# A four-bit feed-forward layer taken into the next batch's attention, tile by tile, on one core

## Chip, cores and metric

One core of a Trainium2 chip. The metric is the device time of one execution in microseconds, the median of 3 runs of the kernel before: 2186.32 us (2185.05 to 2187.38).

## What is computed

Four batches of 1024 rows by 128 columns go through two blocks. The first is a gated retention layer and a layer of small experts. The second, where the change lies, is an attention layer with 16 heads of width 64 and a feed-forward layer whose inputs and weights are rounded to four bits in blocks of 16:

```python
def fp4_quant_dequant(x):
    xb = x.reshape(shape[:-1] + (shape[-1] // BLOCK, BLOCK))
    scale = jnp.maximum(jnp.max(jnp.abs(xb), axis=-1, keepdims=True) / 6.0, 1e-12)
    xn = xb / scale
    idx = jnp.searchsorted(_MID, jnp.abs(xn))
    return (_GRID[idx] * jnp.sign(xn) * scale).reshape(shape)

gate = fp4_linear(x, w_gate)      # 128 -> 352, both sides rounded
up = fp4_linear(x, w_up)          # 128 -> 352
y = fp4_linear(silu(gate) * up, w_down)   # 352 -> 128
```

Around each layer there is a normalisation, a scale and shift from the condition vector, and a gated addition to x. All of this layer is in f32, and batches do not depend on each other.

## The kernel before

A batch is 8 tiles of 128 rows (`TB` = 8), in two groups of four (`NG` = 2, `GT` = 4). The 16 heads go in 8 pairs (`AP` = 8). The four engines each run a list written by hand, with semaphores between them; there is no planner.

**Attention.** `attention_batch(b, first, next_b)` exists once per engine; `batches` (L540) calls it for batch 0, in a loop for batches 1 and 2, and for batch 3. Inside, `pairs_of_batch` (L547) runs pair 0, a loop of three rounds with two pairs each, and the last pair. One pair has 8 steps, one for each query tile, and step i handles i+1 key tiles. On PE, `pair` (L1355) issues in a step: the scores of step i for both heads (`scores_of`, L1314, banks 0 to 3), the transposes of the probabilities of step i-1 (`turn_probs`, L1351, banks 4 and 5) with the values product of step i-2 between its two heads (`values_of`, L1329), and in steps 0 to 3 the projections of the next pair (`project_next`, banks 1 and 3). DVE finds the masked maximum of each head (`masked_max`, L1670) and copies head 1's transposes out (`take_turned`, L515). ACT takes the exponentials (L940), copies head 0's transposes (L513) and the finished values (`take_y`, L927). The scores of the next step go into the same banks, so PE waits for the maxima of the step before. Values of tiles 0 to 3 are collected in bank 6 and those of tiles 4 to 7 in bank 7. Steps carry over: the last transposes and values of a pair come in steps 0 and 1 of the next one.

The inverse sums are turned on PE (`turn_inverses`), written to memory and read back spread over the partitions (SP), and POOL multiplies them into the values (`scale_values`, L767). In the last pair DVE also normalises the next batch in steps 3 and 4 (`norm_group`, L324), and PE projects the next batch's first pair. Then the output projection (L1412) sums the 8 pairs into banks 0 and 1, DVE adds the result to x (`update_group`, L476, L478) and takes new statistics.

**Feed-forward.** All four batches run after the last batch of attention, in a tail. POOL normalises and modulates a batch's rows (`feed_rows`, L788). DVE rounds them (`quantise`, L461 to L470: nine instructions, each of which waits for the one before). PE turns them (L1436), multiplies by gate and up (L1445, L1446), ACT takes the tanh (L1001), DVE forms the gated product (L1743, L1746) and rounds a group of four tiles at once (1408 columns), PE turns that (L1456), ACT copies it (L1007, L1008), and PE multiplies by the down weights (L1464). The tail loops over batches with two half-batch rounds each, `quantise_hidden` (L1749) being the longest piece of each round. The weights are rounded by DVE between the last pair and the last update, and turned by PE at the start of the tail (L1423, L1426).

## Time and profile before

| | |
|---|---|
| median of 3 runs | 2186.32 us |
| the profiled execution, device time | 2179.38 us |
| its span in the trace | 2177.1 us |
| busy: PE, DVE, ACT, POOL | 84%, 57%, 49%, 13% of the span |
| end of batch 0's, 1's, 2's and 3's output projection | 1055.9, 1359.5, 1668.7, 1966.9 us |
| output projection of one batch, 128 instructions on PE in a row | 14.46 us |
| tail (feed-forward of four batches) | 1970 to 2177.1 us |
| mean granted TensorE clock | 0.935 |

The trace gives each engine's instructions with their start, length and what ended an idle time before them. PE's waits matter where PE is busy nearly all the time (attention); in the tail DVE's list matters. A merged row like "x4" is four instructions in a run; an f32 product is two instructions.

### The profile page before, as it was taken

Reading aid. Unit: us, or ns where it says so; the run is one execution under the profiler, and the core shown is the slowest. Engines: PE = TensorE matmul, PEld = TensorE weight load, DVE = VectorE, ACT = ScalarE, POOL = GpSimd, SP = SyncE. Lnnn points to the kernel's source line nnn. Section 1 sums busy time; section 2 is a strip of 40 time slices with the busy share of each in tenths; the row PEclk is TensorE's granted clock in tenths of the full one; section 3 lists DMA queues with packets and bytes.
Section 4 is the critical chain, followed back from the end, with each engine's and each line's share of the span. In section 5 each row is a group of like instructions: output and inputs, shape, how many; then the busy total and the mean of one; then the engine's idle time right before and its main releaser. Section 6 shows DMA issues by size and latency. Waiting matters only on the chain.

```text
span 2177.1 us, 41452 instructions
## 1 busy us (share of the span) xinstructions
PE 1838.9 (84%) x13185; PEld 1113.0 (51%) x13185; DVE 1242.7 (57%) x2775; ACT 1059.6 (49%) x2194; POOL 284.5 (13%) x283
## 2 busy tenths in 40 slices
PE   5888731998988899999999999899998999995444
PEld 3555521222222266666666667566666666664333
DVE  5777795233332455556455554555564555567996
ACT  3333111777766555556356564465653655551111
POOL 3444432000000000000200000000000000002220
PEclk9999755999999899999999999999999999997777
DMA  3000089788877000101001101010010010110000
GB/s 105 1 0 0 21 122 156 91 98 94 98 82 77 31 15 15 27 14 28 14 17 26 27 14 29 2 28 20 20 28 15 15 28 13 27 24 5 10 10 15
DMA packets 78128, 79.43 MB, mean 36 GB/s; under 512 B 4949, under 2 KB 58710, under 8 KB 77895
## 3 DMA queue, kind: packets, MB, share of 16 engines
q1 hardware_dynamic: 78023, 78.08, 22.9%
q8 instruction: 60, 0.98, 0.2%
q14 instruction: 45, 0.37, 0.1%
HBM read 70.06 MB, written 7.60 MB: 36 GB/s over the span
## 4 chain that ended last, share of the span: by engine, by line
PE 56%; DVE 14%; DMA 11%; issue 11%; ACT 3%; POOL 2%; SPq 2%; DVEq 0%; ACTq 0%; POOLq 0%; PEldq 0%
PE banks L1351 14%; PE banks L1314 13%; PE banks L1329 12%; DMA arena<-wT_dram 9%; PE banks L1271 5%; PE banks L1274 3%; PE banks L1412 2%; ACT arena L940 2%; PE banks L1191 2%; SPq L611 1%; PE banks L1182 1%; DMA parts_dram<-arena 1%; DVE arena L535 1%; POOL arena L744 1%; PE banks L1214 1%
## 5 line engine op out<-in xcount | busy, mean ns | idle before, releaser
L1670 DVE CUSTOM_DVE_ANT_0 arena<-banks,mod_rows 128x640 f32<-128x640 f32 (+7 forms) x512 | 368.4, 755 | 228.8 <-PE banks L1314 219.3
L940 ACT ACTIVATE arena<-arena 128x640 f32<-128x640 f32 (+7 forms) x512 | 391.9, 769 | 68.5 <-DVE arena L1670 65.6
L1351 PE MATMUL banks<-const,arena 128*128 128x128 f32 x2304 | 363.6, 285 | 6.9 <-ACT arena L940 4.3
L1314 PE MATMUL banks<-arena 64*128 64x512 f32 (+3 forms) x1536 | 323.5, 518 | 37.5 <-DVE arena L535 24.3
L513 ACT ACTIVATE arena<-banks 128x512 f32<-128x512 f32 (+3 forms) x384 | 174.4, 489 | 357.4 <-PE banks L1351 357.4
L1351 PEld LDWEIGHTS banks<-const,arena 128*128 128x128 f32 x2304 | 245.8, 141 | 165.4 <-issue 147.6
L1329 PE MATMUL banks<-arena 128*64 128x128 f32 x4608 | 308.1, 278 | 2.5 <-DVE arena L515 2.2
L515 DVE COPY arena<-banks 128x512 f32<-128x512 f32 (+3 forms) x384 | 202.2, 555 | 179.1 <-PE banks L1351 176.6
L901 ACT ACTIVATE arena<-banks 128x1024 f32<-128x1024 f32 x256 | 247.3, 1023 | 58.9 <-PE banks L1182 56.3
L1329 PEld LDWEIGHTS banks<-arena 128*64 128x64 f32 x4608 | 246.5, 136 | 44.2 <-issue 41.3
L1629 DVE SCALAR_TENSOR_TENSOR arena<-banks,const,arena 128x512 f32 (+1 forms) x128 | 95.3, 750 | 237.8 <-PE banks L1191 190.5
L1314 PEld LDWEIGHTS banks<-arena 64*128 64x128 f32 x1536 | 142.2, 186 | 166.9 <-issue 139.9
L767 POOL TENSOR_TENSOR arena<-arena,mod_rows 128x512 f32<-128x512 f32 x64 | 80.1, 1274 | 1068.4 <-DMA mod_rows<-inv_dram 1068.4
L1182 PE MATMUL banks<-arena 99*128 (+1 forms) x512 | 148.4, 391 | 20.0 <-ACT arena L901 14.0
L1191 PE MATMUL banks<-arena 128*32 128x512 f32 x1024 | 137.3, 608 | 15.8 <-DVE arena L1629 15.4
L1271 PE MATMUL banks<-arena 128*128 128x512 f32 x256 | 126.2, 619 | 3.6 <-ACT arena L927 1.8
L1182 PEld LDWEIGHTS banks<-arena 99*128 99x128 bf16 x512 | 32.5, 98 | 170.9 <-ACT arena L901 84.8
L535 DVE COPY arena<-banks 128x512 f32<-128x512 f32 x96 | 66.4, 692 | 92.2 <-PE banks L1271 80.7
L940 ACT ACTIVATION_READ_ACCUMULATOR arena<-arena 128x1 f32 x512 | 97.9, 191 | 0.0
L1456 PE MATMUL banks<-const,arena 128*128 128x128 f32 (+1 forms) x96 | 23.4, 393 | 85.1 <-DVEq L1754 85.1
L533 ACT ACTIVATE arena<-banks 128x512 f32<-128x512 f32 x96 | 56.6, 590 | 75.5 <-PE banks L1271 70.8
L1152 PE MATMUL banks<-const,arena 128*128 128x128 f32 x32 | 8.6, 434 | 71.2 <-POOL arena L444 71.2
(171 smaller groups left out, 2022.7 us busy)
## 6 DMA issues: line engine op xcount, KB each, us to landing
arena<-wT_dram SPq DMA_DIRECT2D x64, 512.0 KB, 22.5
mod_rows<-inv_dram SPq DMA_DIRECT2D x64, 256.0 KB, 4.1
arena<-in_qkv SPq DMA_DIRECT2D x34, 192.0 KB, 3.9
arena<-parts_dram SPq DMA_DIRECT2D x48, 128.0 KB, 5.4
parts_dram<-arena SPq DMA_DIRECT2D x8, 384.0 KB, 8.5
x<-in_x SPq DMA_DIRECT2D x4, 512.0 KB, 8.6
wT_dram<-arena SPq DMA_DIRECT2D x8, 256.0 KB, 4.5
out<-x SPq DMA_DIRECT2D x8, 256.0 KB, 2.3
```

The costliest lines, as they stand in the source:

```text
L513: eng.activation(to, frm, ACT.Copy).then_inc(a["t0_sb"], 1)
L515: eng.tensor_copy(to, frm).then_inc(a["t1_sb"], 1)
L901: act.activation(hidden[:, u, :], banks[:, 2 * (u % 2):2 * (u % 2) + 2, :].rearrange("p n t -> p (n t)"), ACT.Gelu).then_inc(e["gelu"], 1)
L940: act.activation(row, row, ACT.Exp, bias=neg_max[:, u:u + 1], scale=-1.0, accum_out=denom[:, parity, u:u + 1]).then_inc(a["exp"], 1)
L1182: last = pe.matmul(bank(2 * (u % 2) + n), w1_stack[0:KST, pair * P:(pair + 1) * P], stack_flat[0:KST, ds(cj, 1), :].rearrange("k o t -> k ...
L1191: last = pe.matmul(bank(4 + half)[32 * n:32 * n + 32, :], w2_pairs[:, 4 * half + n, :], hidden[:, 2 * half + n // 2, n % 2 * GW:(n % 2 + 1 ...
L1271: last = pe.matmul(bank(to), w_qkv[:, parity, which, :], hT[:, g, :], start=True, stop=True)
L1314: last = pe.matmul(bank(2 * hh + at // GW)[:, 0:w], q_pair[head, parity, i * P:(i + 1) * P], k_pair[head, parity, at:at + w], start=True, ...
L1329: last = pe.matmul(bank(6 + i // GT)[hh * AD:(hh + 1) * AD, i % GT * P:(i % GT + 1) * P], v_pair[:, parity, kk, hh * AD:(hh + 1) * AD], pr ...
L1351: last = pe.transpose(bank(turn_bank(i, hh, q))[:, kk % GT * P:(kk % GT + 1) * P], probs[:, 2 * (i % 2) + hh, kk * P:(kk + 1) * P], ident)
L1629: dve.scalar_tensor_tensor(out=slot, in0=bank(4 + half), scalar=cst("b2")[:, half:half + 1], in1=slot, op0=ALU.add, op1=ALU.mult).then_inc ...
L1670: dve.tensor_tensor_reduce(out=probs[:, 2 * (step % 2) + hh, 0:w], in0=banks[:, 2 * hh:2 * hh + 2, :].rearrange("p n t -> p (n t)")[:, 0:w ...
```

## The change

The feed-forward layer of batches 0, 1 and 2 leaves the tail. Batch b-1's eight tiles run inside the attention of batch b: tile 0 to 6 in pairs 1 to 7, tile 7 between the eight pieces of the output projection. The tail keeps batch 3 alone. One tile has five places on PE in a pair: turn the rounded rows (end of step 0), gate (end of step 1), up (step 2), turn the rounded hidden rows (step 6), down (step 7). On ACT: copy the turned rows (step 0), tanh (1), two copies of the turned hidden rows (7). On DVE: the gated product (2), the hidden product and three steps of rounding (3), three more (4), the last three (5), three steps of rounding the rows of the next tile (6), the other six, and the addition to x (7). Rows are rounded tile by tile in 128 columns and hidden rows in 352, in pieces of the split-up `quantise`.

All this uses one bank, 7. So the values of a pair all pass through bank 6: tiles 4 to 7 may start only after ACT has copied tiles 0 to 3 away, and the next pair's tile 0 only after the second copy. The normalised rows of the next batch are turned in bank 7 and not 6, after a wait for tile 6's addition. The weights are rounded and turned after batch 0 (banks 4, 5 and 7), not after batch 3. POOL feeds the rows of batches 1 and 2 right after their statistics; those of batch 3 stay last. SP stores a batch's output in one transfer of 512 KB after the next batch's attention. Not shown in the diff: the splitting of `quantise`, the ACT helpers of the same names, SP's list, the tail cut to one batch (same functions), and new buffers.

```diff
...
-        NORM_BANKS = (6, 0)
+        NORM_BANKS = (7, 0)
+        FFN_BANK = 7
+        WEIGHT_BANKS = (4, 5, 7)
...
-            pair(AP * b, 0, 0, False, 0)
+            pair(AP * b, 0, 0, False, 0, None)
             with eng.Fori(0, AP // 2 - 1) as i:
-                pair(AP * b + 2 * i + 1, 2 * i + 1, 1, True, i + 1)
-                pair(AP * b + 2 * i + 2, 2 * i + 2, 0, True, i + 1)
-            pair(AP * b + AP - 1, AP - 1, 1, True, None)
+                pair(AP * b + 2 * i + 1, 2 * i + 1, 1, True, i + 1, 2 * i)
+                pair(AP * b + 2 * i + 2, 2 * i + 2, 0, True, i + 1, 2 * i + 1)
+            pair(AP * b + AP - 1, AP - 1, 1, True, None, AP - 2)
...
-                pool.wait_ge(f["rows_q"], ONE + NG * b)
+                pool.wait_ge(h["rows_step"], ONE + QUANT_STEPS * TB * b)
...
                 rstd_of_batch(pool, 3, b)
-            with pool.Fori(1, B) as b:
                 feed_rows(b)
...
-                    act.activation(yT[:, ds(p, 1), half * GW:(half + 1) * GW].rearrange("p o t -> p (o t)"), bank(6 + half),
+                    act.activation(yT[:, ds(p, 1), half * GW:(half + 1) * GW].rearrange("p o t -> p (o t)"), bank(6),
...
+                        if tile is not None and not first:
+                            m = TB * (b - 1) + tile
+                            if step == 0:
+                                take_rows_tile(m)
+                            if step == 1:
+                                tanh_tile(m)
+                            if step == 7:
+                                take_hidden_tile(m)
...
+                def take_hidden_tile(m):
+                    act.wait_ge(h["hT"], ONE + m + 1)
+                    act.wait_ge(h["out"], ONE + m)
+                    act.activation(t_quantT[:, 0:2, :], bank(FFN_BANK)[:, 0:2 * P].rearrange("p (c n) -> p c n", c=2), ACT.Copy).then_inc(h["hT_sb"], 1)
+                    act.activation(t_quantT[0:FC[2], 2, :], bank(FFN_BANK)[0:FC[2], 2 * P:3 * P], ACT.Copy).then_inc(h["hT_sb"], 1)
...
                         pe.wait_ge(a["v_sb"], ONE + 2 * n + 2)
+                        pe.wait_ge(a["y"], ONE + 2 * n)
                     if i == GT:
-                        pe.wait_ge(a["y"], ONE + 2 * n)
+                        pe.wait_ge(a["y"], ONE + 2 * n + 1)
...
-                            last = pe.matmul(bank(6 + i // GT)[hh * AD:(hh + 1) * AD, i % GT * P:(i % GT + 1) * P],
+                            last = pe.matmul(bank(6)[hh * AD:(hh + 1) * AD, i % GT * P:(i % GT + 1) * P],
...
+                        if tile is not None and not first:
+                            m = TB * (b - 1) + tile
+                            if step == 0:
+                                turn_rows_tile(m)
+                            if step == 1:
+                                gate_tile(m)
+                            if step == 2:
+                                up_tile(m)
+                            if step == 6:
+                                turn_hidden_tile(m)
+                            if step == 7:
+                                down_tile(m)
...
-                            pe.wait_ge(a["y"], ONE + 2 * n + 1)
+                            if not first:
+                                pe.wait_ge(h["delta"], ONE + TB * b - 1)
...
+                def turn_rows_tile(m):
+                    pe.wait_ge(h["rows_step"], ONE + QUANT_STEPS * (m + 1))
+                    pe.wait_ge(h["delta"], ONE + m)
+                    pe.transpose(bank(FFN_BANK)[:, 0:P], t_rows, ident).then_inc(h["rowsT"], 1)
+
+                def gate_tile(m):
+                    pe.wait_ge(h["rowsT_sb"], ONE + m + 1)
+                    pe.matmul(bank(FFN_BANK)[:, 0:FI], t_rowsT, gateT[:, 0:FI], start=True, stop=True).then_inc(h["gate"], 1)
+
+                def up_tile(m):
+                    pe.wait_ge(h["gated"], ONE + m + 1)
+                    pe.matmul(bank(FFN_BANK)[:, 0:FI], t_rowsT, upT[:, 0:FI], start=True, stop=True).then_inc(h["up"], 1)
+
+                def turn_hidden_tile(m):
+                    pe.wait_ge(h["hidden_step"], ONE + HIDDEN_STEPS * (m + 1))
+                    for c in range(3):
+                        last = pe.transpose(bank(FFN_BANK)[0:FC[c], c * P:(c + 1) * P], t_quant[:, c * P:c * P + FC[c]], ident)
+                    last.then_inc(h["hT"], 1)
+
+                def down_tile(m):
+                    pe.wait_ge(h["hT_sb"], ONE + 2 * m + 2)
+                    for c in range(3):
+                        last = pe.matmul(bank(FFN_BANK)[:, 0:D], t_quantT[0:FC[c], c, :], downT[0:FC[c], c, :],
+                                         start=(c == 0), stop=(c == 2))
+                    last.then_inc(h["out"], 1)
...
+                if not first:
+                    m = TB * b - 1
+                    if next_b is not None:
+                        pe.wait_ge(a["v_sb"], ONE + 2 * AP * next_b + 2)
+                    turn_rows_tile(m)
                 for p in range(AP):
+                    if not first:
+                        if p == 1:
+                            gate_tile(m)
+                        if p == 2:
+                            up_tile(m)
+                        if p == 6:
+                            turn_hidden_tile(m)
+                        if p == 7:
+                            down_tile(m)
                     pe.wait_ge(a["scaled"], ONE + 2 * AP * b + 2 * p + 2)
...
+                        if tile is not None and not first:
+                            m = TB * (b - 1) + tile
+                            if step == 2:
+                                gate_tile(m)
+                            if step == 3:
+                                hidden_tile(m)
+                            if step == 4:
+                                quantise_magic(dve, hidden_chain, t_hidden, FI)
+                            if step == 5:
+                                quantise_hidden_tile(m)
+                        if not first:
+                            if step == 6:
+                                scale_rows_tile(TB * (b - 1) + p, p)
+                            if step == 7:
+                                quantise_rows_tile(TB * (b - 1) + p, p)
+                        if tile is not None and not first and step == 7:
+                            update_tile(m, tile)
...
+                def hidden_tile(m):
+                    dve.wait_ge(h["up"], ONE + m + 1)
+                    hidden_chain.at(ONE + HIDDEN_STEPS * m)
+                    hidden_chain.link(dve.scalar_tensor_tensor(out=t_hidden, in0=t_gated, scalar=0.5, in1=bank(FFN_BANK)[:, 0:FI],
+                                                               op0=ALU.mult, op1=ALU.mult))
+                    quantise_scale(dve, hidden_chain, t_hidden, FI)
+
+                def quantise_hidden_tile(m):
+                    dve.wait_ge(h["hT"], ONE + m)
+                    quantise_round(dve, hidden_chain, t_quant, FI)
...
+                def scale_rows_tile(m, t):
+                    dve.wait_ge(f["rows"], ONE + NG * b)
+                    apart(dve)
+                    row_chain.at(ONE + QUANT_STEPS * m)
+                    quantise_scale(dve, row_chain, rows_tile(t), D)
+
+                def quantise_rows_tile(m, t):
+                    apart(dve)
+                    quantise_magic(dve, row_chain, rows_tile(t), D)
+                    dve.wait_ge(h["rowsT"], ONE + m)
+                    quantise_round(dve, row_chain, t_rows, D)
+                    apart(dve)
+
+                def update_tile(m, t):
+                    dve.wait_ge(h["out"], ONE + m + 1)
+                    apart(dve)
+                    gates = mod_rows[:, ds(B + b - 1, 1), 3, :].rearrange("p o d -> p (o d)")
+                    dve.tensor_tensor(t_delta, bank(FFN_BANK)[:, 0:D], gates, ALU.mult).then_inc(h["delta"], 1)
+                    dve.wait_ge(h["delta"], ONE + m + 1)
+                    apart(dve)
+                    x_tile = x[:, ds(TB * (b - 1) + t, 1), :].rearrange("p o d -> p (o d)")
+                    dve.tensor_tensor(x_tile, x_tile, t_delta, ALU.add).then_inc(h["x"], 1)
+
...
```

**Order on PE, end of step 7 of an interior pair (batches 1 and 2)**, before; L1351 turns step 6's probabilities, and L1314 are the next pair's first scores:

```order
L1341 REGISTER_ALU
L1351 MATMUL banks<-const,arena 128x128 [waits a_t0_sb]
L1351 MATMUL banks<-const,arena 128x128 x2
L1306 REGISTER_ALU [waits a_k_sb,a_q_sb]
L1314 MATMUL banks<-arena 128x128 [waits a_max]
L1306 REGISTER_ALU
L1314 MATMUL banks<-arena 128x128 [waits a_max]
```

and in the changed kernel, where L1400 and L1362 are the same instructions:

```order
L1400 MATMUL banks<-const,arena 128x128 [waits a_t0_sb]
L1400 MATMUL banks<-const,arena 128x128 x2
L1482 ISA
L1484 MATMUL banks<-arena 128x128 [waits h_hT_sb]
L1484 MATMUL banks<-arena 128x128 x2
L1354 REGISTER_ALU [waits a_k_sb,a_q_sb]
L1362 MATMUL banks<-arena 128x128 [waits a_max]
L1354 REGISTER_ALU
```

L1484 (`down_tile`) now stands between the transposes and the next scores, and waits for ACT's copies.

**Order on ACT, the same place**, before: the exponentials of step 7 (L940), then the next pair's copies (L513).

```order
L938 REGISTER_ALU
L940 ACTIVATE arena<-arena 128x1024 [waits a_max]
L938 REGISTER_ALU
L940 ACTIVATE arena<-arena 128x1024 [waits a_max]
L507 REGISTER_ALU
L510 REGISTER_ALU [waits a_pT]
L513 ACTIVATE arena<-banks 128x512 [waits a_pv]
```

Now, with L965 for the exponentials:

```order
L531 ACTIVATE arena<-banks 128x384 [waits a_pT]
L963 REGISTER_ALU
L965 ACTIVATE arena<-arena 128x1024 [waits a_max]
L963 REGISTER_ALU
L965 ACTIVATE arena<-arena 128x1024 [waits a_max]
L1024 ACTIVATE arena<-banks 128x256 [waits h_out,h_hT]
L1025 ACTIVATE arena<-banks 96x128
L525 REGISTER_ALU
L528 REGISTER_ALU [waits a_pT]
```

The two copies that `down_tile` waits for (L1024, L1025) come behind both exponentials of step 7.

**Order on DVE, from the copy in step 4 to the maximum of step 5 (interior pair)**, before:

```order
L507 REGISTER_ALU
L510 REGISTER_ALU [waits a_pT]
L515 COPY arena<-banks 128x512 [waits a_pv]
L1664 REGISTER_ALU
L1666 REGISTER_ALU [waits a_s]
L1670 ISA arena<-banks,mod_rows 128x768 [waits a_pT]
```

and in the changed kernel:

```order
L528 REGISTER_ALU [waits a_pT]
L533 COPY arena<-banks 128x512 [waits a_pv]
L472 SCALAR_TENSOR_TENSOR arena<-arena 128x352
L299 REGISTER_ALU
L474 TENSOR_SCALAR arena<-arena 128x352 [waits h_hidden_step]
L299 REGISTER_ALU
L475 TENSOR_SCALAR arena<-arena 128x352 [waits h_hidden_step]
L299 REGISTER_ALU
L1766 REGISTER_ALU [waits h_hidden_step]
L1768 REGISTER_ALU [waits a_s]
L1772 ISA arena<-banks,mod_rows 128x768 [waits a_pT]
L1772 ISA arena 128x1
```

L472, L474 and L475 of the rounding come before the maximum of step 5, and each is awaited, the last one too.

## Rows read from the trace of the kernel before

**Rows 1.** Busy time by stretch: us, PE, PEld, DVE, ACT, POOL; clock; DMA

```profile
1504.50:1539.60 35.10, 34.01 (x289) 22.86 (x289) 19.80 (x48) 20.49 (x51) 2.50 (x2) 1.00 0.09 21
2001.60:2050.30 48.70, 24.80 (x112) 18.94 (x112) 45.11 (x56) 9.23 (x26) 10.93 (x8) 0.75 0.04 11
```

**Rows 2.** Order of time on PE in the tail: start us, us, what

```profile
2001.67 1.53 PE L1456 MATMUL banks<-const,arena 128*128 128x128 f32 x6 [11.89 <-DVEq L1754]
...
2144.25 1.54 PE L1456 MATMUL banks<-const,arena 128*128 128x128 f32 x6 [9.47 <-DVEq L1754]
```

**Rows 3.** Order of time on POOL, feeding rows after a batch

```profile
1063.62 1.04 POOL L788 TENSOR_TENSOR arena<-x,meanvar 128x512 f32<-128x512 f32 x1 [0.20 <-POOL rstd L314]
...
1068.74 1.04 POOL L788 TENSOR_TENSOR arena<-x,meanvar 128x512 f32<-128x512 f32 x1
...
1972.87 1.80 POOL L314 TENSOR_TENSOR rstd<-rstd,minus_half 128x8 f32 x1 [0.19 <-POOL rstd L311]
```

**Rows 4.** Order of time on DVE, first quantisation of rows in the tail

```profile
1972.15 0.69 DVE L461 TENSOR_REDUCE arena<-arena 128x32 f32<-128x512 f32 x1
```

**Rows 5.** Order of time on PE in the tail, one group's products

```profile
2054.59 0.49 PE L1456 MATMUL banks<-const,arena 128*128 128x128 f32 x3
2054.92 1.73 PE L1464 MATMUL banks<-arena 128*128 128x128 f32 x12
2056.49 0.76 PE L1445 MATMUL banks<-arena 128*128 128x352 f32 x2
...
2058.85 0.60 PE L1436 MATMUL banks<-const,arena 128*128 128x128 f32 x4
```

**Rows 6.** Order of time on PE, end of an interior pair

```profile
1497.23 1.31 PE L1329 MATMUL banks<-arena 128*64 128x128 f32 x20
...
1504.50 0.49 PE L1314 MATMUL banks<-arena 64*128 64x128 f32 x4
1505.20 1.07 PE L1351 MATMUL banks<-const,arena 128*128 128x128 f32 x8 [0.21 <-ACT arena L940]
```

**Rows 7.** Order of time on ACT, the same pair

```profile
1495.56 0.59 ACT L927 ACTIVATE arena<-banks 128x512 f32 x1
...
1505.02 0.19 ACT L940 ACTIVATION_READ_ACCUMULATOR arena<-arena 128x1 f32 x1
```

**Rows 8.** Order of time on ACT in the tail, copies of turned hidden rows

```profile
2002.68 0.38 ACT L1007 ACTIVATE arena<-banks 128x256 f32<-128x256 f32 x1 [12.32 <-PE banks L1456]
2002.96 0.26 ACT L1008 ACTIVATE arena<-banks 96x128 f32<-96x128 f32 x1
```

**Rows 9.** Order of time on DVE, steps 4 and 5 of a pair

```profile
1526.34 0.69 DVE L515 COPY arena<-banks 128x512 f32<-128x512 f32 x1 [0.38 <-PE banks L1351]
1527.98 0.96 DVE L1670 CUSTOM_DVE_ANT_0 arena<-banks,mod_rows 128x768 f32<-128x768 f32 x1 [0.94 <-PE banks L1314]
```

**Rows 10.** Groups by form: one gated product on DVE, busy us, mean ns

```profile
L1743 DVE SCALAR_TENSOR_TENSOR arena<-arena,banks 128x352 f32<-128x352 f32 x32 | 16.6, 518 | 5.8 <-DVE arena L470 2.4 <-ACT arena L1001 1.7 <-DVE x L478 1.5
```

**Rows 11.** Order of time on POOL, scaling inside a pair

```profile
1526.38 2.50 POOL L767 TENSOR_TENSOR arena<-arena,mod_rows 128x512 f32<-128x512 f32 x2 [32.77 <-DMA mod_rows<-inv_dram]
```

**Rows 12.** Order of time on DVE, one bitwise step beside POOL and alone

```profile
1993.74 1.83 DVE L466 TENSOR_SCALAR arena<-arena 128x1408 uint32<-128x1408 uint32 x1
...
2017.41 0.90 DVE L466 TENSOR_SCALAR arena<-arena 128x1408 uint32<-128x1408 uint32 x1
```

**Rows 13.** Order of time on DVE, last pair of a batch, step 5

```profile
1628.59 0.96 DVE L1670 CUSTOM_DVE_ANT_0 arena<-banks,mod_rows 128x768 f32<-128x768 f32 x1 [0.30 <-issue]
```

**Rows 14.** Order of time on DVE, weights' quantisation, first and last step

```profile
1949.21 1.26 DVE L461 TENSOR_REDUCE arena<-arena 128x70 f32<-128x1120 f32 x1
...
1957.01 1.33 DVE L470 TENSOR_TENSOR arena<-arena 128x1120 f32<-128x1120 f32 x1
```

**Rows 15.** Order of time on DVE, after the output projection of batch 0

```profile
1055.05 0.69 DVE L476 TENSOR_TENSOR delta_g<-banks,mod_rows 128x512 f32<-128x512 f32 x1 [12.71 <-PE banks L1412]
```

**Rows 16.** Order of time on PE, first scores of the second batch

```profile
1058.86 0.49 PE L1314 MATMUL banks<-arena 64*128 64x128 f32 x4 [2.95 <-DVE delta_g L476]
```

More of the change, by code:

```diff
@@ L212, in block_model_kernel @@
         q_peak, q_scale, q_inv = (carve4(FW // QB) for _ in range(3))
+        t_rows, t_rowsT, t_delta = carve4(P), carve4(P), carve4(D)
+        t_tanh, t_gated, t_hidden, t_quant = (carve4(FI) for _ in range(4))
+        t_quantT = carve4(3, P)
         carve4 = Carver(PHASE)
@@ L276, in block_model_kernel @@
         f = sems("f_", "zero free w xn rows rows_q rows_qT wq wT wT_sb x_sb up tanh gated hidden hidden_q hT h_sb out delta x")
-        mask_ready = sem("mask_ready")
+        h = sems("h_", "rows_step rowsT rowsT_sb gate tanh gated up hidden_step hT hT_sb out delta x")
         f_step = sem("f_step")
-        counters = [c for group in (r, e, a, f) for c in group.values()]
+        counters = [c for group in (r, e, a, f, h) for c in group.values()]
         block = ctx.enter_context(nc.Block())
@@ L989, in _ @@
-            act.activation(downT[0:FC[2], 2, :], bank(2)[0:FC[2], 2 * P:3 * P], ACT.Copy).then_inc(f["wT_sb"], 1)
+                if first:
+                    for n, (to, width) in enumerate(((gateT, 3 * P), (upT, 3 * P))):
+                        act.wait_ge(f["wT"], ONE + n + 1)
+                        act.activation(to, bank(WEIGHT_BANKS[n])[:, 0:width], ACT.Copy).then_inc(f["wT_sb"], 1)
+                    act.wait_ge(f["wT"], ONE + 3)
+                    down = bank(WEIGHT_BANKS[2])
+                    act.activation(downT[:, 0:2, :], down[:, 0:2 * P].rearrange("p (c n) -> p c n", c=2), ACT.Copy).then_inc(f["wT_sb"], 1)
+                    act.activation(downT[0:FC[2], 2, :], down[0:FC[2], 2 * P:3 * P], ACT.Copy).then_inc(f["wT_sb"], 1)
+                else:
+                    m = TB * b - 1
+                    take_rows_tile(m)
+                    tanh_tile(m)
+                    take_hidden_tile(m)
@@ L1472, in _ @@
             gate_and_up(0, 0, (2, 3))
-            with pe.Fori(0, B - 1) as b:
-                for g in range(NG):
-                    after = (b + g, 1 - g)
-                    gate_and_up(*after, (0, 1))
-                    down(b, g)
-                    gate_and_up(*after, (2, 3))
-                    turn_rows(b + 1, g)
-            gate_and_up(B - 1, 1, (0, 1))
-            down(B - 1, 0)
-            gate_and_up(B - 1, 1, (2, 3))
-            down(B - 1, 1)
+            gate_and_up(0, 1, (0, 1))
+            down(0, 0)
+            gate_and_up(0, 1, (2, 3))
+            down(0, 1)
         @block.vector
@@ L1713, in attention_batch @@
                 pairs_of_batch(dve, b, pair)
[L1714 removed]
+                if first:
                     dve.wait_ge(f["w"], ONE + 16 * 5)
```

161 lines of the change are left out of this document (90 added, 71 removed).

## Prediction

> **What bounds the kernel now.** I read first the busy time of two stretches [rows 1]. In an interior pair of attention, 35.1 us, PE is busy 34.0 us, at the full clock (1.00, which is 2.4 GHz), and DVE 19.8 us: PE is the bound, and DVE has 15 us to spare. In one batch's round of the feed-forward tail, 48.7 us, it is the reverse: DVE is busy 45.1 us and PE half the time, at a mean clock of 0.75. So the change takes work from a stretch that DVE bounds into one that PE bounds, where DVE is free on average. Next I read the tail in order of time on PE [rows 2]: its long idle times (11.9 and 9.5 us) end with DVE's rounding of the hidden rows. The same point of the first and of the last batch lie at 2001.67 and 2144.25 us. Last I read one interior pair on PE, ACT and DVE side by side [rows 6, 7, 9], because the question is not how much is added but where in a pair the added pieces stand, and who waits.
>
> **Taken out of the tail.** Three batches go. From 2001.67 to 2144.25 us are exactly three batch periods: 142.6 us [rows 2]. But the remaining batch starts later. Before, POOL had batch 0's rows ready since long, and DVE began to round rows at 1972.15 us, right after the last statistics [rows 4]. Now the rows are batch 3's: POOL's power ends at 1974.67 us, and four instructions for the first group take 5.12 us (1063.62 to 1068.74, where nothing disturbed them) [rows 3], so DVE begins at 1979.8, 7.7 us later. DVE and POOL disturb each other in the rounding of rows now, and no longer in that of the first hidden group, which costs and saves about the same (one slow row: 1.83 against 0.90 us [rows 12]). Gain: 142.6 - 7.7 = **134.9 us**.
>
> **PE's work comes along.** A tile at full clock, from start to start [rows 5]: turned rows 0.60/4 = 0.15; gate and up (2056.49 to 2058.85 for two tiles) 1.18; three transposes 0.33; three down products (2054.92 to 2056.49 for two tiles) 0.79. Together 2.45 us. PE has one spare us in a pair, so I hide none of it: 24 tiles, **+58.8 us**.
>
> **The wait for down.** PE reaches the end of step 7 at 1504.50 us, where the next pair's scores now start [rows 6]. The last exponential of step 7 ends on ACT at 1505.21 [rows 7]. Only then does ACT copy the turned hidden rows: 0.28 and 0.26 us from start to end [rows 8], so PE can go on at about 1505.9 us, 1.4 us late. DVE's pieces of steps 5 and 6 shift the maxima of step 7, hence the exponentials, by a few tenths more than PE itself is shifted: 1.5 us. Ends: 0.5 us, if PE's own delay grows with everything else, and 3 us, if all of DVE's lateness comes on top. The 0.21 us that PE waited after the scores [rows 6] is absorbed, and some 0.6 in a last pair. For 21 tiles in pairs: 31.5 - 5.6 = **+26 us**. Behind this wait stand the next scores and transposes, so nothing of it is hidden.
>
> **The wait for the gated product.** Up stands at the end of step 2; DVE's product takes 0.52 us [rows 10] and starts after DVE's copy of that step, which leaves PE about 0.25 us: 21 x 0.25 = **+5 us** (ends 0 and 0.5 each).
>
> **DVE's own work.** The pieces of 352 columns take 0.52 us with two inputs [rows 10] and, scaled from the 1408-column row (0.90 us [rows 12]) with a fixed part, about 0.35 with one. Steps 3, 4 and 5 get 1.7, 1.3 and 1.7 us, steps 6 and 7 with the rows and the update 1.0 and 2.9 us: 9 us with the gated product, inside 15 us of spare time. Locally it is tight. Before the maxima of step 5 DVE idles 0.94 us [rows 9] and gets 1.3 us plus a restart of 0.2, so it becomes late by about 0.5, and by about 1.2 before step 6. PE needs a maximum only at the next scores, some 1 to 1.5 us after it is there, so this uses up the slack and costs PE little. What tips it is POOL: its scaling of the values, two instructions, 2.5 us, starts at 1526.38, beside DVE's step 4 [rows 11]. A one-input step of the rounding took 1.83 us beside POOL and 0.90 alone [rows 12]. I allow 0.4 us in each of 18 interior pairs, **+7 us** (ends 0 and 2.5 a pair).
>
> By the Trainium skill (SBUF — State Buffer, "SBUF: two separate sides") DVE and POOL share one port pair under an exclusive lock that is held for the whole instruction, and the other engine blocks fully. The slow row agrees. By that rule each of the two one-input steps may wait out a whole scaling instruction, which would be the third rival's price below and not my 0.4.
>
> In the last pair of a batch DVE also normalises the next batch in steps 3 and 4. There it idled only 0.30 us before step 5 [rows 13], so added work runs straight into PE: about 2.6 us in batches 1 and 2, and 0.5 us in batch 3, which has no next batch: **+5.7 us**.
>
> **Output projection.** The tile's pieces stand between eight blocks of products, 14.46 us in all (table of the profile above), 1.8 each: longer than each piece's chain on ACT or DVE except the rounding, which has four blocks (7.2 us) for some 5 us. Only its PE time counts, and that is in the 58.8. New is a wait for DVE's last projection copy before it, in batches 1 and 2: 1 us each, **+2 us**.
>
> **Nothing counted.** The weights' rounding takes 9.1 us (1949.21 to 1958.34) [rows 14] and moves beside the output projection of batch 0, where DVE idled 12.7 us [rows 15]; its transposes and copies fall into the 2.95 us in which PE waited for DVE's addition [rows 16]. If that cover is short, it costs 2 us once. The single bank for values: PE starts the values of tile 4 at 1497.23 us [rows 6], ACT's copy of the first half ends at 1496.15 [rows 7], so 1.1 us are to spare, and more than that for the next pair's tile 0. POOL's feeding (10 us) and SP's one store stand beside a first pair that has no tile; the weight loads queued behind the store are needed a pair later.
>
> **Sum.** 58.8 + 26 + 5 + 7 + 5.7 + 2 = 104.5 us added, 134.9 taken: -30.4 us. The profiled execution took 2179.4 us (span 2177.1), so it would be 2149.0. The median of the runs shown is 6.9 us above that execution; from it I get **2156 us**.
>
> **Rivals.**
>
> *PE's waits are absorbed.* PE is later by 2.45 us a pair, and DVE and ACT get that time too. If down's wait and DVE's lateness vanish in it, only PE's work and the 2 us remain: 2186.3 - 134.9 + 60.8 = 2112 us. For it: DVE has 15 spare us. Against: the chain scores, maximum, exponential, copy, down lies within step 7, and PE's extra work there comes only after it. Chance 0.15.
>
> *The single bank decides.* The exponentials of step 5 come later by DVE's lateness, about 0.5 to 1.5 us, and the copy to be awaited stands behind them with 1.1 us to spare. At 0.7 us for each of 21 pairs: 2171 us. Chance 0.12.
>
> *DVE becomes the bound between steps 4 and 6 (slower).* If both one-input steps of the rounding wait out POOL's scaling instructions, up to 2.5 us, and what was spare is gone already, PE loses 2.1 us a pair more than I allow: 21 x 2.1 = 44, 2200 us. It decides from 30.4/21 = 1.45 us a pair upward. For it: POOL stands exactly there, and DVE waits out each step's completion. Against: the pair's largest idle times of DVE come in steps 7 and 0, so lateness doesn't carry into the next pair. Chance 0.18.
>
> *The tiles don't overlap as intended*, because a semaphore order makes engines wait in turn for a whole pair's step elsewhere: gain and loss of either sign, chance 0.05.
>
> **Numbers.** My own case has 0.50. Within 0.2% (4.4 us, about what a measurement of this kernel can tell from no change) lie only the edges of two cases. Faster: own case 0.48, absorbed 0.15, bank 0.11, and 0.02: 0.76. Slower: the DVE case 0.17 and 0.02: 0.19. No change: 0.05. The range goes from the absorbed case, 2112, to just short of the slow one, 2195 us; my own case alone would be 2140 to 2175.
>
> **What would show it.** Right: the tail from the last output projection to the end is 75 us long and not 210; in an interior pair of batches 1 to 3 the period is 39 to 40 us and not 35.1, with PE idle about 1.5 us before the first down product, released by ACT's copy; pairs of batch 0 are unchanged; DVE's idle before the maxima of steps 5 and 6 is nearly gone; the clock in attention stays 1.00. Wrong: a period of 42 us or more with PE waiting for maxima (the DVE case), a period under 38 (absorbed), or PE waiting for ACT's copy of the values before tile 4 (the bank).

## The result, and the profile after

The changed kernel takes 2175.24 us (median of 6 runs, 2166.74 to 2183.07) beside 2186.44 us (6 runs) of the kernel before: ratio 0.9941, interval 0.9916 to 0.9966. So it is faster, by 11 us (0.6%) and not by 30: its slowest run lies below the fastest of the kernel before, 2184.96 us. The time lies inside the forecast's range, 2112 to 2195 us, but just outside the 2140 to 2175 us of its own case. The forecast of 2156 us had the right side and a gain nearly three times too large.

The profiled execution of the change, 2183.07 us, is the slowest of its six. The expert stage ahead of attention, whose code is the same in both, ran at different clocks in the two profiles, and the first pair of attention began 19 us later. The next two fences are the busy time of 400 to 800 us, before and after, in the columns of [rows 1].

```profile
400.00:800.00 400.00, 357.35 (x2179) 108.68 (x2179) 141.69 (x282) 263.92 (x318) 9.00 (x9) 0.97 0.62 72
```

```profile
400.00:800.00 400.00, 364.62 (x2027) 105.64 (x2026) 132.13 (x256) 254.48 (x293) 8.35 (x9) 0.90 0.62 72
```

Over the ten kernels profiled in this study this start lies anywhere from 798.5 to 819.5 us, and by and large it comes later the lower the clock of that stretch is, from 0.98 down to 0.90. All comparisons of single profiles below therefore go from the first pair's copy of the inverses on ACT (800.46 before, 819.47 after) to the end of the span: "attention and tail". Before it takes 1376.6 us, after 1361.7: **14.9 us less**. The "period" of a pair is the distance between two such copies. This is the order of time on ACT after:

```profile
819.47 0.25 ACT L998 ACTIVATE arena<-banks 16x128 f32<-16x128 f32 x1
...
1512.09 0.25 ACT L998 ACTIVATE arena<-banks 16x128 f32<-16x128 f32 x1
...
1552.29 0.25 ACT L998 ACTIVATE arena<-banks 16x128 f32<-16x128 f32 x1
```

Interior pairs of batch 0 take 35.3 us as before; those of batches 1 to 3 take 40.0 to 40.5 us, on average 4.9 more. The busy time of one of them and of the tail, to be held against [rows 1]:

```profile
1535.00:1575.40 40.40, 38.17 (x306) 25.45 (x305) 27.50 (x70) 22.12 (x55) 2.51 (x2) 1.00 0.09 19
2095.00:2181.00 86.00, 36.70 (x192) 28.83 (x190) 54.52 (x85) 9.79 (x28) 12.72 (x11) 0.71 0.04 13
```

PE is still the bound in a pair, at full clock. The order of time on PE in that pair (the pieces of the tile are L1465, L1469, L1473, L1478 and L1484):

```profile
1536.49 0.94 PE L1484 MATMUL banks<-arena 128*128 128x128 f32 x6 [1.12 <-ACT arena L1025]
1537.35 0.57 PE L1362 MATMUL banks<-arena 64*128 64x128 f32 x4
...
1543.21 0.27 PE L1465 MATMUL banks<-const,arena 128*128 128x128 f32 x1
1543.41 0.70 PE L1362 MATMUL banks<-arena 64*128 64x256 f32 x4
...
1548.12 0.76 PE L1469 MATMUL banks<-arena 128*128 128x352 f32 x2
1548.81 0.92 PE L1362 MATMUL banks<-arena 64*128 64x384 f32 x4
...
1551.86 0.86 PE L1473 MATMUL banks<-arena 128*128 128x352 f32 x2
1552.65 1.13 PE L1362 MATMUL banks<-arena 64*128 64x512 f32 x4
...
1564.64 2.65 PE L1362 MATMUL banks<-arena 64*128 64x512 f32 x8 [0.20 <-DVE arena L1772]
...
1569.98 0.49 PE L1478 MATMUL banks<-const,arena 128*128 128x128 f32 x3
1570.40 1.99 PE L1362 MATMUL banks<-arena 64*128 64x512 f32 x8
```

From start to start the pieces cost 0.86, 0.20, 0.69, 0.79 and 0.42 us: 2.96, not 2.45. Before down stands ACT's copy, with 1.12 us. And the scores of step 6 (1564.64) have a wait in them that shows only in part as idle time: the same row before was

```profile
1530.06 1.78 PE L1314 MATMUL banks<-arena 64*128 64x512 f32 x8
```

so the step is 2.65 + 0.20 - 1.78 = 1.07 us longer; a wait in the middle of a group of products counts as busy in its row. Less the 0.2 us absorbed after the scores of step 0 [rows 6], 2.96 + 1.12 + 1.07 - 0.2 = 4.95, the period's growth. Prices and wait for down are the same in all 18 interior pairs, within 0.02 us. The lateness at step 6 is not. From the start of the transposes ahead of these scores to the start of those behind them it was 2.41 us in every pair before; now it is 3.3 to 3.9, on average 1.14 more.

In the output projection, where the tile's pieces stand between products that like them fill the whole 128 by 128 tile, the same five cost 0.14, 0.59, 0.59, 0.33 and 0.67 us: 2.32. Gate there, in the order of time on PE:

```profile
2089.00 0.76 PE L1469 MATMUL banks<-arena 128*128 128x352 f32 x2
2089.59 1.95 PE L1514 MATMUL banks<-arena 128*128 128x128 f32 x16
```

Why the scores of step 6 are late stands in the order of time on POOL and on DVE:

```profile
1559.61 2.51 POOL L793 TENSOR_TENSOR arena<-arena,mod_rows 128x512 f32<-128x512 f32 x2 [37.81 <-DMA mod_rows<-inv_dram]
```

```profile
1561.25 1.25 DVE L472 SCALAR_TENSOR_TENSOR arena<-arena 128x352 f32<-128x352 f32 x1
1562.54 0.34 DVE L474 TENSOR_SCALAR arena<-arena 128x352 uint32<-128x352 uint32 x1
1562.91 0.34 DVE L475 TENSOR_SCALAR arena<-arena 128x352 f32<-128x352 f32 x1
1563.62 0.96 DVE L1772 CUSTOM_DVE_ANT_0 arena<-banks,mod_rows 128x768 f32<-128x768 f32 x1 [0.36 <-DVE arena L475]
...
1568.17 1.09 DVE L1772 CUSTOM_DVE_ANT_0 arena<-banks,mod_rows 128x896 f32<-128x896 f32 x1 [0.36 <-PE banks L1400]
```

L472 takes two inputs from SBUF. It starts beside POOL's scaling, which ends at 1562.12, and itself ends 0.38 us after that. The one-input steps L474 and L475 behind it take their usual 0.34 us, but only because POOL has ended by then. In one of the 18 interior pairs, the last of batch 3, the order falls otherwise, here on POOL and on DVE:

```profile
2025.87 2.85 POOL L793 TENSOR_TENSOR arena<-arena,mod_rows 128x512 f32<-128x512 f32 x2 [38.13 <-DMA mod_rows<-inv_dram]
```

```profile
2027.07 0.52 DVE L472 SCALAR_TENSOR_TENSOR arena<-arena 128x352 f32<-128x352 f32 x1
2027.62 1.30 DVE L474 TENSOR_SCALAR arena<-arena 128x352 uint32<-128x352 uint32 x1
```

L472 starts 0.04 us before the second of POOL's two instructions (at 2027.11) and takes 0.52 us; the one-input step behind it starts beside that instruction, takes 1.30 us and ends 0.20 us after it. So what pays is the step that meets a running instruction of POOL, be it one with a single input. And each maximum (L1772) behind a piece of the rounding starts 0.36 us after that piece.

The waits of PE by the line awaited (us in total, times, longest) show what the pieces of the tile wait for in the whole run: down 23.6 us in 21 pairs, up 2.7 us in only three.

```profile
PE banks L1484 <- ACT arena L1025: 23.6, 21, 1.1
...
PE banks L1473 <- DVE arena L1835: 2.7, 3, 0.9
```

The tail behind the last output projection ends with one feed-forward round and is 77.4 us long (2101.90 + 1.95 to the end):

```profile
2101.90 1.95 PE L1514 MATMUL banks<-arena 128*128 128x128 f32 x16
...
2147.83 1.54 PE L1564 MATMUL banks<-const,arena 128*128 128x128 f32 x6 [9.67 <-DVEq L1921]
...
2175.22 1.78 PE L1572 MATMUL banks<-arena 128*128 128x128 f32 x12
```

### The profile page after: what moved, and what is told of

Read it like the earlier page. It is cut to its first block, busy times and chain, and to the rows that moved or that the text cites. A ratio compares the mean times of both kernels' runs of the same rounds, so it can differ in the third digit from the quotient of the medians.

```text
span 2181.2 us, 42154 instructions
## 1 busy us (share of the span) xinstructions
PE 1882.2 (86%) x13185; PEld 1123.1 (51%) x13185; DVE 1296.0 (59%) x3135; ACT 1066.4 (49%) x2212; POOL 279.3 (13%) x283
## 4 chain that ended last, share of the span: by engine, by line
PE 64%; issue 13%; DVE 8%; DMA 7%; ACT 4%; POOL 2%; SPq 1%; DVEq 1%; ACTq 0%; POOLq 0%; PEldq 0%
PE banks L1362 14%; PE banks L1400 13%; PE banks L1378 11%; PE banks L1319 5%; DMA arena<-wT_dram 4%; PE banks L1239 3%; PE banks L1230 3%; PE banks L1322 3%; PE banks L1514 2%; ACT arena L965 2%; DMA parts_dram<-arena 1%; ACT arena L926 1%; PE banks L1262 1%; DVE arena L553 1%; PE banks L1484 1%
## 5 line engine op out<-in xcount | busy, mean ns | idle before, releaser
L1772 DVE CUSTOM_DVE_ANT_0 arena<-banks,mod_rows 128x640 f32<-128x640 f32 (+7 forms) x512 | 369.5, 755 | 209.5 <-PE banks L1362 166.5
L965 ACT ACTIVATE arena<-arena 128x640 f32<-128x640 f32 (+7 forms) x512 | 392.8, 770 | 91.1 <-DVE arena L1772 88.3
L1362 PE MATMUL banks<-arena 64*128 64x512 f32 (+3 forms) x1536 | 344.0, 519 | 41.5 <-DVE arena L553 24.3
L1400 PE MATMUL banks<-const,arena 128*128 128x128 f32 x2304 | 363.7, 285 | 2.0 <-DVE arena L533 0.8
L1400 PEld LDWEIGHTS banks<-const,arena 128*128 128x128 f32 x2304 | 246.0, 141 | 158.9 <-issue 141.8
L1362 PEld LDWEIGHTS banks<-arena 64*128 64x128 f32 x1536 | 153.0, 187 | 179.1 <-issue 131.2
L1230 PE MATMUL banks<-arena 99*128 (+1 forms) x512 | 154.5, 408 | 21.3 <-ACT arena L926 16.0
L1239 PE MATMUL banks<-arena 128*32 128x512 f32 x1024 | 147.3, 649 | 8.0 <-DVE arena L1730 7.5
L965 ACT ACTIVATION_READ_ACCUMULATOR arena<-arena 128x1 f32 x512 | 97.2, 190 | 0.0
L1319 PEld LDWEIGHTS banks<-arena 128*128 128x128 f32 x256 | 48.1, 207 | 41.5 <-issue 39.4
L1322 PE MATMUL banks<-arena 128*128 128x128 f32 x512 | 67.0, 275 | 0.0
```

The source lines that it names most:

```text
L965: act.activation(row, row, ACT.Exp, bias=neg_max[:, u:u + 1], scale=-1.0, accum_out=denom[:, parity, u:u + 1]).then_inc(a["exp"], 1)
L1230: last = pe.matmul(bank(2 * (u % 2) + n), w1_stack[0:KST, pair * P:(pair + 1) * P], stack_flat[0:KST, ds(cj, 1), :].rearrange("k o t -> k ...
L1239: last = pe.matmul(bank(4 + half)[32 * n:32 * n + 32, :], w2_pairs[:, 4 * half + n, :], hidden[:, 2 * half + n // 2, n % 2 * GW:(n % 2 + 1 ...
L1319: last = pe.matmul(bank(to), w_qkv[:, parity, which, :], hT[:, g, :], start=True, stop=True)
L1322: last = pe.matmul(bank(to)[:, k * P:(k + 1) * P], hT[:, g, k * P:(k + 1) * P], w_qkv[:, parity, which, :], start=True, stop=True)
L1362: last = pe.matmul(bank(2 * hh + at // GW)[:, 0:w], q_pair[head, parity, i * P:(i + 1) * P], k_pair[head, parity, at:at + w], start=True, ...
```

## Experiments

Two numbers are given for each: the whole time, and attention and tail in its profile (1376.6 before, 1361.7 after).

**Copies one step earlier.** ACT takes the turned hidden rows in step 6 and not in step 7, so that the copies no longer stand behind step 7's exponentials.

```
-                            if step == 7:
+                            if step == 6:
```

> The changed kernel with ACT's two copies of the turned hidden rows at the end of step 6, ahead of step 7's exponentials. In the changed kernel an interior pair takes 40.3 us; PE idles 1.13 us before down, released by the second copy. Theory A (the wait for down is a wait on ACT's order alone): the idle before down vanishes, the pair takes 39.1 to 39.3 us, 21 pairs give 21 to 25 us. Rival B (DVE bounds the pair): the idle comes back before the scores or the transposes, and the pair stays within 0.3 us of 40.3.

Measured: 2148.31 us (4 runs), ratio to before 0.9798 (0.9757 to 0.9839); attention and tail 1339.1, 22.6 less than the change. PE's idle time before down is gone. So the wait for down, a term of 26 us of the forecast, was real and was one of order only. In batch 3 the period is 38.6 to 38.9 us, under the 39.1 expected; in batches 1 and 2 it alternates, 38.8 to 39.0 and 40.1 to 40.4. What appears every second pair is in the order of time on DVE:

```profile
1523.06 0.29 DVE L1772 CUSTOM_DVE_ANT_0 arena<-banks,mod_rows 128x128 f32<-128x128 f32 x1 [3.14 <-issue]
...
1602.33 0.29 DVE L1772 CUSTOM_DVE_ANT_0 arena<-banks,mod_rows 128x128 f32<-128x128 f32 x1 [3.05 <-issue]
```

DVE stands 3.1 us for nothing that the profile shows, four times, each where its loop over two pairs branches back. In the change idle times of 3.05 to 3.36 us stand at the same four places (the first of batch 2 at 1542.25, 3.05 us). There the view puts their end down to PE's transposes, since PE is late as well, by down's wait.

**Scaling later.** POOL waits for the maxima of a later pair before it scales the values.

```
+                    if p < AP - 2:
+                        pool.wait_ge(a["max"], ONE + 2 * TB * (AP * b + p + 2) + 2)
+                    elif p == AP - 2:
+                        pool.wait_ge(a["max"], ONE + 2 * TB * (AP * b + p + 2))
```

> The changed kernel with POOL's scaling of the values held back by one wait until DVE's first maxima of the pair after, where DVE idles (3 us), away from the rounding of step 4. Theory A (lock between POOL and DVE): DVE's first instruction of step 4's rounding takes 0.52 us and not 1.25, PE's scores of step 6 take 1.9 to 2.1 us and not 2.65, the pair takes 39.5 to 39.8 us. Rival B (DVE's awaited chain alone makes it late): 0.52 us as well, but the pair stays at 40.1 to 40.3 us, since each awaited step and the restart of 0.36 us are still there.

Measured: 2148.36 us in one run, attention and tail 1345.7 (16.0 less than the change), period 39.5 us, 0.75 less. Groups by form show the step L472 of 352 columns, busy us and mean ns, in the change and here:

```profile
L472 DVE SCALAR_TENSOR_TENSOR arena<-arena 128x352 f32<-128x352 f32 x24 | 25.9, 1080 | 0.1
```

```profile
L472 DVE SCALAR_TENSOR_TENSOR arena<-arena 128x352 f32<-128x352 f32 x24 | 13.4, 560 | 0.1
```

The scores of step 6, in this kernel's order of time on PE:

```profile
1579.72 2.19 PE L1366 MATMUL banks<-arena 64*128 64x512 f32 x8
```

They have no idle time ahead and 2.19 instead of 2.65 us (1.9 to 2.1 was expected): 0.66 of 1.07 us is gone. Over the 18 interior pairs the lateness at step 6 is 0.41 us, in every one of them, instead of 1.14. L472 takes 0.52 us in all tiles but the last one, which stands in the output projection (1.55). The collision of DVE with POOL is thus shown to be the larger part of DVE's lateness. It is as the Trainium skill has it (SBUF — State Buffer, "SBUF: two separate sides"): an instruction of DVE with two SBUF inputs also takes the shared port pair, and is blocked while a GpSimd instruction that reads SBUF holds it.

**Up's product issued twice.** TensorE computes up a second time into the same place, an addition of work alone.

```
+                    pe.matmul(bank(FFN_BANK)[:, 0:FI], t_rowsT, upT[:, 0:FI], start=True, stop=True)
```

> The changed kernel with the up product of every tile issued twice (same operands, same result). It prices a 352-column product in a run against one by itself. Theory A (a product by itself costs 0.1 to 0.2 us more than in a run, which is why PE's work came to 2.96 us a tile and not 2.45): the pair grows by 0.59 us, though up itself took 0.79. Rival: no start-up price, a product costs 0.79 here because the attention's other traffic slows it, and the pair grows by 0.8 us. If PE did not bound the pair, it would grow by less than 0.3 us.

Measured: 2178.57 us in one run, attention and tail 1364.5, only 2.8 more than the change, period 40.0 to 40.5 us, no longer than in the change. By the sign that the expectation named, growth under 0.3 us, PE would not be the bound of the pair; both of its forecasts of 0.59 and 0.8 us are missed. The order of time on PE:

```profile
1546.60 0.86 PE L1473 MATMUL banks<-arena 128*128 128x352 f32 x2
1547.30 0.75 PE L1474 MATMUL banks<-arena 128*128 128x352 f32 x2
1547.98 1.13 PE L1362 MATMUL banks<-arena 64*128 64x512 f32 x4
```

Up now costs 1.38 us to the next start, 0.59 more than 0.79. 24 x 0.59 = 14 us were added and 2.8 came out. So the work did grow, and a wait shrank. The reason is on the other engine: with PE later, DVE's L472 meets POOL's scaling later and waits for it less (mean 689 ns against 1080), and the scores of step 6 take 2.49 us with no idle time, 0.36 less than the 0.20 + 2.65 of the change. Over all 18 interior pairs the lateness at step 6 averages 0.54 us instead of 1.14, which is as much as was added. PE's work and the collision are not independent terms: what one adds, the other partly gives back. That also says that the price of a product isn't one number: a second one in a row adds 0.59, one alone between others 0.69 to 0.79.

**One bank only.** The kernel before, with the pair outputs through bank 6 alone and the waits which that needs, the next batch's rows turned in bank 7, and no tiles.

```
-        NORM_BANKS = (6, 0)
+        NORM_BANKS = (7, 0)
...
                         pe.wait_ge(a["v_sb"], ONE + 2 * n + 2)
+                        pe.wait_ge(a["y"], ONE + 2 * n)
                     if i == GT:
-                        pe.wait_ge(a["y"], ONE + 2 * n)
+                        pe.wait_ge(a["y"], ONE + 2 * n + 1)
...
-                            last = pe.matmul(bank(6 + i // GT)[hh * AD:(hh + 1) * AD, i % GT * P:(i % GT + 1) * P],
+                            last = pe.matmul(bank(6)[hh * AD:(hh + 1) * AD, i % GT * P:(i % GT + 1) * P],
```

> The kernel before with one part of the change alone: both halves of a pair's values pass through bank 6, with the waits for ACT's copies. Theory A (1.1 us to spare): interior pair 35.1 us as before, the whole within 0.2% of the kernel before. Rival (the bank is a bound of its own): PE waits for ACT's copy before the values of tile 4 or of tile 0, 0.5 us or more a pair, 35.6 us and up.

Measured: 2186.68 us in one run, attention and tail 1376.7 against 1376.6, periods 35.3. The single bank costs nothing in the pairs as they were, and in the change no wait of PE for ACT's copy of the values (L952) stands in its list of waits, with DVE late as it is there. That rival is out.

**Both edits together** (copies earlier, scaling later).

> Both earlier edits together: ScalarE takes the hidden tile one step earlier (which took an interior pair from 40.25 to a mean of 39.5 us in batches 1 and 2 and to 38.7 in batch 3), and GpSimd's value scaling starts only after the maxima of the later pair (which took 0.75 off a pair by itself). Theory (two separate costs, one wait for the hidden copy and one for the shared port): they add up, a pair of batch 3 takes 38.0 to 38.2 us, attention and tail together take 1322 to 1328 us (1339.1 with the first edit alone, 1361.7 in the change), the time is about 2131 to 2138 us. Rival (the two edits cured the same wait, TensorE waiting for ScalarE and VectorE at one place): batch 3 stays at 38.6 to 38.9 and attention and tail at 1337 to 1341.

Measured: 2138.88 us (4 runs), ratio 0.9779 (0.9740 to 0.9818); attention and tail 1326.1, period in batch 3 38.07 us. The two costs add up (38.7 of the first edit less 0.6, where the second alone gave 0.75), as two separate waits should. In batches 1 and 2 the periods still alternate, 38.1 and 39.5.

**Straight pairs.** Both edits, and DVE's pairs written out instead of looped. The expectation speaks of batches 1 and 2, but the edit writes out batch 3's pairs as well: `not first` holds there too.

```
+            if unrolled:
+                for i in range(AP // 2 - 1):
+                    two(i)
+            else:
+                with eng.Fori(0, AP // 2 - 1) as i:
+                    two(i)
...
-                pairs_of_batch(dve, b, pair)
+                pairs_of_batch(dve, b, pair, not first)
```

> The kernel with both edits, and VectorE's loop over the pairs of batches 1 and 2 is written out in straight code, no branch back. Theory (VectorE stands 3.1 us at the back branch of its inner loop, whose body grew, because its instructions have to be fetched anew): the idle time of about 3.1 us before the first maximum of every other pair in batches 1 and 2 falls to the 0.5 of batch 3, the periods there no longer alternate and are those of batch 3, and attention and tail fall by 5 to 7 us. Rival one (the stall is a wait for TensorE or ScalarE at that place): it stays and so do the periods. Rival two (long straight code has to be fetched as well, at the same price): the idle time moves to other places and the total is the same within 1 us.

Measured: 2119.74 us in one run; attention and tail 1319.4, 6.7 less than with both edits. All inner periods of batches 1 and 2 are now 37.9 to 38.2, which is 6.2 us less in all. Those of batch 3 fell too, from 38.07 to 37.9, 0.9 us in all. At the place where DVE stood 3.07 us with both edits

```profile
1521.89 0.29 DVE L1776 CUSTOM_DVE_ANT_0 arena<-banks,mod_rows 128x128 f32<-128x128 f32 x1 [3.07 <-issue]
```

it doesn't wait at all in straight code:

```profile
1503.12 0.29 DVE L1783 CUSTOM_DVE_ANT_0 arena<-banks,mod_rows 128x128 f32<-128x128 f32 x1
```

and nothing took its place: in the loop's pairs no idle time of DVE without a cause in the profile is over 0.43 us. Only the outer loop over batches 1 and 2, which is still a loop, shows 3.18 us at its branch back (1393.65). The traffic of one instruction queue falls with it; the rows of the DMA queues (packets, MB, share) of both edits and of this kernel are

```profile
q14 instruction: 71, 0.58, 0.1%
```

```profile
q14 instruction: 63, 0.52, 0.1%
```

The stall belongs to the branch back, and rival two (straight code has to be fetched at the same price) falls as well. The inner loop's body grew with the change: DVE's busy instructions in one pair from 48 [rows 1] to 70, and the trace's records of DVE from one branch back to the next, with those of its sequencer, from 228 to 330. With 228 no such stall was there, while the much longer outer loop of the kernel before shows it once, at 1368.27 us (3.07 us). The Trainium skill has a rule that fits (Runtime: NRT & Kernel Launch, "Instruction fetch mechanics"): a taken branch whose target isn't in the two pages of 256 instructions at hand must first fetch the target's page. The runs fit it but don't show the limit: batch 3's copy of the loop has 329 records and stands only 0.52 and 0.49 us (1884.99 and 1965.08 in the change). No run changed the length of a body alone.

**Lazy waits.** Both edits, the loop as it was, and DVE doesn't await the last step of a piece of the rounding before the next maximum, only before the next piece.

```
-                                hidden_tile(m)
+                                hidden_tile(m, wait=False)
...
+                                hidden_chain.settle()
```

> The kernel with both edits, and VectorE no longer waits for the last step of a piece of its rounding chain before the next maximum, only before the next piece of the chain. Theory (the gap of 0.36 us that VectorE shows before a maximum after each awaited chain still lies on the path of TensorE's scores): 0.2 to 0.4 us less for each interior pair, 4 to 8 us in all against the kernel with both edits. Rival (VectorE is ahead of TensorE once the hidden copy is early and the port is free): no change, within 1 us of attention and tail.

Measured: 2122.87 us in one run; attention and tail 1317.2, 8.9 less than with both edits, period in batch 3 37.71, 0.36 less. The gap of 0.36 us before a maximum was on the path, once a pair: the lateness at step 6 went from 0.40 to 0.04 us in the interior pairs.

**All four.**

> All four edits: hidden copy a step earlier, scaling later, the last step of a piece not awaited before the next maximum, VectorE's pair loop written out. Theory: the sum of what each gives, attention and tail 1312 to 1322 us, time 2122 to 2133 us, with all interior pairs of batches 1 to 3 alike at 37.7 to 38.1 us. Rival (TensorE's own work of 35.3 + 2.96 us bounds the pair, 38.2): nothing beyond the kernel with both edits in straight code.

Measured: 2122.44 us (4 runs), ratio to before 0.9700 (0.9664 to 0.9736), against 0.9941 of the change. Attention and tail 1311.3, just under the 1312 to 1322 expected, periods 37.5 to 37.9 in batches 1 to 3. The scores of step 6:

```profile
1572.68 1.82 PE L1377 MATMUL banks<-arena 64*128 64x512 f32 x8
```

That is 0.04 us above the 1.78 of before: DVE's lateness is used up. This version beats both kernels, the one before by some 64 us and the change by some 53. Whole times don't tell it from the one run of straight pairs (2119.74); attention and tail, 8.1 us shorter, do. They also rule out that PE's own 2.96 us a pair bound it from below: a pair grew by 2.4 us. PE's small waits are gone (0.21 us in [rows 6]), and groups beside a piece come out shorter from start to start: the two projections of 128x512 of steps 0 and 1 take 1.72 us instead of 1.81.

## Why the prediction was right in direction and wrong in size

From one profile to the other 15 us too little came out in attention and tail: -14.9 and not the -30.4 of the sum. The tail, from the end of the last output projection, takes 77.4 us instead of 210.2: 132.8 taken. What stands ahead of it takes 117.9 more.

| term | predicted | measured, how |
|---|---|---|
| tail | -134.9 | -132.8 |
| PE's work, 24 tiles | 58.8 | 69.1 (21 x 2.96 + 3 x 2.32) |
| wait for down, less absorbed | 26 | 19.4 (23.6 - 21 x 0.2) |
| DVE's lateness, 18 pairs | 7 | 20.5 (18 x 1.14) |
| gated, last pairs, output projection | 12.7 | 8.9 (what is left, not measured by itself) |

**Right:** the tail. It is 77.4 us long for 75, and the weights' rounding cost next to nothing: it runs from 1061.25 us while PE projects, PE's scores then waited 1.96 us for DVE's addition, less than in [rows 16], and the step from batch 0 to batch 1 grew by 0.7 us. The place and releaser of the wait for down were right, and its size nearly (1.12 for 1.5 us). The few tenths that DVE's lateness was to add to it didn't come: it is 1.12 us in the kernel with later scaling too. The clock, batch 0 and the bank were as said. The wait for the gated product was counted at 0.25 a pair and is about 0.1 in an interior pair, by the starts of its neighbours.

**Wrong, first: "Together 2.45 us".** The prices came from the tail, where products of one kind follow one another [rows 5]. Between scores and transposes each piece stands alone, and gate and up cost 0.69 and 0.79 instead of 0.59, the transposes 0.42 for 0.33, rows 0.20 for 0.15, down 0.86 behind its wait for 0.79. Half a microsecond by 21 is some 10 us. The three tiles in the output projection came at 2.32 us, near the forecast's price, with the same code: the neighbours make the difference. What in them does it stays open. The doubled product points the same way.

**Wrong, second: "I allow 0.4 us in each of 18 interior pairs".** It is 1.14 on average, another 13 us. POOL's scaling was named as what tips it, and experiment bears that out, but by another step: the prediction costed the two one-input steps, and the step that loses in 17 of the 18 pairs is the two-input one ahead of them, 0.52 us alone and 1.25 beside POOL. That step beside POOL had no price in the sum. 0.73 of the 1.14 us go with the collision. The rest is the restart after an awaited piece, which was put at 0.2 us and is 0.36: not awaiting the last step took 0.36 us off each pair. The third rival, which would have had 2.1 us a pair more, had the right mechanism and too high a price: one instruction of DVE waits once, for what is left of one instruction of POOL.

**Not foreseen:** the branch back. It costs the change almost nothing while down's wait covers it: interior periods average 40.3 us in batches 1 and 2 and 40.2 in batch 3. Once that wait was gone, it was worth some 6 of the 6.7 us that straight pairs brought.

What stays open: why the expert stage's clock differs between executions, from which length or place a loop's branch back stalls, and why batch 3's pairs, once written out, are only 0.2 us late at step 6 where the others stay at 0.4.

## What to carry to other kernels

Price a piece of work by a row in which it has the neighbours it will have, not by a row from a run of its like, and read a wait also out of the length of a group's row, not only out of the idle time before it. When work is woven into a busy loop, its last small copy is worth placing before the long instructions of its step, and every step on DVE that works from SBUF to SBUF away from GpSimd's work: here both are edits of a few lines, and together they took 35.6 us off attention and tail, more than twice what the change itself brought. After a loop's body has grown, look at the first instruction behind its branch back.

## What the runs showed of the hardware that was not expected

- At the branch back of its loop DVE stood 3.05 to 3.15 us (in the kernel with the copies earlier and in that with both edits) when the trace had 330 records of it a round, not at all with 228, 0.5 us in batch 3's copy with 329, and not in straight code.
- Beside GpSimd's product of two SBUF inputs, DVE's step with two SBUF inputs took 1.25 us instead of 0.52, and a one-input step of the same width that met it took 1.30 instead of 0.34. DVE's copies out of a bank took their 0.69 us beside it as well (2026.46 us in the change).
- The same piece on TensorE, a product of 128x352, cost 0.59 us from start to start between the products of the output projection and 0.69 to 0.79 between scores and transposes, in every tile.
- Added work on TensorE, 0.59 us a pair, left the period as it was, because it moved DVE's step partly out of GpSimd's way (mean 689 ns instead of 1080).
- The same code in the same place ran at a granted clock of 0.97 in one execution and of 0.90 in another (400 to 800 us), and what followed began 19 us later, more than the change's whole gain.
